# Gate vectors turned by TensorE, and a rearranged last head group, in an adaptive-layernorm transformer block

**Profile.** The page is one execution under the profiler, slowest core; times in us unless marked ns, Lnnn a source line. Parts: engine busy times, 40 slices in busy tenths (PEclk is TensorE's granted clock), DMA queues, the critical chain, the costliest instruction groups (busy, mean ns, idle before and its releaser), DMA issues.

```text
span 664.8 us, 9889 instructions; the slowest of 8 cores (644.8 to 664.8 us)
## 1 busy us (share of the span) xinstructions
PE 592.4 (89%) x3884; PEld 384.5 (58%) x3884; DVE 459.9 (69%) x761; ACT 275.2 (41%) x513; POOL 305.8 (46%) x169
## 2 busy tenths in 40 slices
PE   2268899979799999999999999995999799979997
PEld 2157797959567645445454544443444456858885
DVE  4699896454478676787868788783687983685353
ACT  1316634632200254555555565552556143362200
POOL 1128739543373355465646746463267353621000
PEclk8589999989889999999999999998699799989999
DMA  7996626334567122426152242514007514620010
GB/s 219 311 338 239 222 91 204 105 120 128 154 165 152 65 80 82 96 64 128 42 120 64 77 83 90 104 64 34 1 33 241 156 67 172 211 77 1 33 60 35
DMA packets 82162, 78.53 MB, mean 118 GB/s; under 512 B 57506, under 2 KB 64034, under 8 KB 81444
## 3 DMA queue, kind: packets, MB, share of 16 engines
q1 hardware_dynamic: 82116, 77.91, 41.1%
HBM read 66.81 MB, written 9.97 MB: 115 GB/s over the span
## 4 chain that ended last, share of the span: by engine, by line
PE 66%; DMA 11%; DVE 9%; POOL 5%; SPq 5%; ACT 3%; issue 1%; ACTq 0%; DVEq 0%
PE ps L1607 14%; PE ps L1624 10%; PE ps L1581 10%; PE ps L1551 9%; PE ps L1777 9%; PE ps L1638 5%; DMA xb<-in_x 3%; PE ps L1661 2%; DMA stage_g<-in_wT 2%; PE ps L1564 2%; POOL hT L800 2%; POOL w L922 2%; DMA qst<-shift_row 2%; DMA stage_e<-in_wmodT 2%; PE ps L1585 1%
## 5 line engine op out<-in xcount | busy, mean ns | idle before, releaser
L1290 DVE TENSOR_REDUCE maxp<-ps 128x1 f32<-128x512 f32 (+2 forms) x320 | 182.0, 602 | 86.5 <-PE ps L1581 56.2
L1088 ACT ACTIVATE probs<-ps 128x512 f32<-128x512 f32 (+1 forms) x320 | 162.2, 533 | 157.7 <-PE ps L1610 79.9
L906 POOL TENSOR_TENSOR probs<-probs,probs 128x1920 f32<-128x1920 f32 (+3 forms) x64 | 158.0, 2474 | 125.6 <-ACT probs L1088 110.5
L1607 PE MATMUL ps<-qst,kst 98*128 98x512 f32 (+1 forms) x320 | 138.1, 438 | 10.9 <-DMA qst<-shift_row 7.7
L1581 PE MATMUL ps<-kst,qst 96*128 96x512 f32 (+2 forms) x320 | 124.9, 408 | 5.9 <-DVE maxp L1290 3.5
L1607 PEld LDWEIGHTS ps<-qst,kst 98*128 98x128 f32 x320 | 61.4, 193 | 86.0 <-ACT probs L1088 54.1
L1624 PE MATMUL ps<-probs,v 128*32 128x512 f32 (+15 forms) x1024 | 86.1, 409 | 0.0
L800 POOL TENSOR_TENSOR hT<-hf,hT 128x512 fp32r<-128x512 f32 x32 | 50.5, 1588 | 46.1 <-ACT hT L954 45.9
L1581 PEld LDWEIGHTS ps<-kst,qst 96*128 96x128 f32 x320 | 63.8, 200 | 10.6 <-DVE maxp L1290 4.7
L1551 PE MATMUL ps<-hT,wk 128*128 128x512 f32 x192 | 50.8, 415 | 10.5 <-POOL hT L800 8.8
L1551 PE MATMUL ps<-hT_own,wq 128*128 128x512 f32 x192 | 54.8, 428 | 5.2 <-POOL hT_own L817 4.7
(11 more groups left out here) (127 smaller groups left out, 678.5 us busy)
## 6 DMA issues: line engine op xcount, KB each, us to landing
stage_l<-in_wmodT SPq DMA_DIRECT2D x25, 512.0 KB, 3.9
stage<-in_wmodT SPq DMA_DIRECT2D x16, 512.0 KB, 17.4
kst<-k_scratch SPq DMA_DIRECT2D x21, 256.0 KB, 4.8
qst<-q_scratch SPq DMA_DIRECT2D x21, 256.0 KB, 4.7
xa<-in_x SPq DMA_DIRECT2D x4, 1024.0 KB, 8.2
k_scratch<-qhl SPq DMA_DIRECT2D x8, 512.0 KB, 4.8
stage_q<-in_wq SPq DMA_DIRECT2D x4, 1024.0 KB, 7.9
stage_g<-in_wo SPq DMA_DIRECT2D x8, 512.0 KB, 4.5
```

The lines of the kernel that those rows point to most:

```text
L906: nc.gpsimd.tensor_tensor(both, both, probs[second % PB][:, 2 * j + 1:NT, :, :], ALU.add).then_inc(pair_added, 1)
L1088: nc.scalar.activation(probs[tile % PB][:, u0:u1, :, :].rearrange("p u h r -> p (u h r)"), s_exp[:, n % 2, 0:(u1 - u0) * P], ACT.Exp, scal ...
L1290: nc.vector.tensor_reduce(maxp[:, g % 2, u, t0 // ROUND_TILES:t0 // ROUND_TILES + 1], s_max[:, r % RING_BUFS, 0:(t1 - t0) * P], AX.X, ALU. ...
L1607: ins = nc.tensor.matmul(s_exp[:, n % 2, 0:(u1 - u0) * P], kst[i][0:3 * D + 2, k * P:(k + 1) * P], qst[i][0:3 * D + 2, u0:u1, :], start=Tr ...
```

**Timings so far.**

| what | value |
|---|---|
| median of three executions | 666.32 us (661.13, 666.32, 721.06) |
| the profiled execution | 667.12 us, span of its slowest core (core 1) 664.8 us |
| spans of cores 0 to 7 | 644.8, 664.8, 651.6, 659.1, 662.9, 654.2, 645.3, 652.1 us |
| busy of 664.8 us: TensorE / VectorE / ScalarE / GpSimd | 592.4 / 459.9 / 275.2 / 305.8 us |
| core 1, 460 to 470 us (group 6): TensorE busy, granted clock | 5.52 us of 10, 0.50 |
| core 1, 470 to 480 us: the same | 10.00 us of 10, 0.68 |
| core 1, 515 to 520 us (group 7): the same | 0.72 us of 5, 0.73 |
| core 1, 450 to 470 us: DMA | mean 28 GB/s, 1598 of 1759 packets under 512 B |
| core 4: its longest wait in group 6, TensorE for ScalarE | 3.3 us |
| gate stores issued, cores 0, 1, 3, 4, 6 | 450.9, 468.2, 453.8, 463.8, 453.0 us |

**Computes.**

```
mod = (silu(c) @ wmod)                      # (2, 6 * 1024): sa, ca, ga, sb, cb, gb
ga, gb = (2 * (g >= 0) - 1) * maximum(|g|, 0.25)      # the two gate vectors
h = layernorm(x) * (1 + ca) + sa
x = x + ga * attention(h)                   # 32 heads, 8 KV heads, causal, T = 2048, then @ Wo
h = layernorm(x) * (1 + cb) + sb
x = x + gb * (h @ W.T + b + routed low-rank term(h))
```

**Patch.** The gate store is no longer issued in group 6 from the columns of `mod`. At step 2 of group 7 TensorE transposes the two gates into PSUM, at step 4 VectorE copies them to `gate_rows`, and one DMA stores them by rows; the first output product now waits for that copy. The first three `wo` rows are loaded at the end of group 6, ahead of group 7's shift rows, and split at steps 0, 2 and 12 of group 7 in place of 8, 13 and 18 (the high part; the low part a step later). Late rows: two in group 0 where there were none, six in group 7 in place of eight.

```diff
-LATE_STEPS = [()] + [(18, 25, 32)] * 5 + [(18, 28)] + [(0, 2, 4, 6, 11, 16, 21, 26)]
+LATE_STEPS = [(24, 30)] + [(18, 25, 32)] * 5 + [(18, 28)] + [(4, 7, 10, 14, 18, 22)]
+GATES_AT = (2 * KB, 5 * KB)
+WO_SPLIT = [(HKV - 1) * NS + s for s in (0, 2, 12, 16, 25, 30)]
+GATES_STEP = (HKV - 1) * NS + 2
...
+        gate_rows = small("gate_rows", [KB, 2, P])
...
-                    if g == GATES_GROUP:
-                        sp.wait_ge(mod_final, 2)
-                        for gi, first in enumerate((2 * KB, 5 * KB)):
-                            sp.dma_start(GATES[gi, :].rearrange("(k p) -> p k", p=P),
-                                         mod[:, first:first + KB], allow_slow_non_contiguous=True).then_inc(gates_out, 16)
-                    if g == HKV - 1:
-                        sp.wait_ge(max_scores, LAST_USE[HKV - 1] + 1)
+                    late = [j + len(LATE_HOMES) for j in range(LATE_BEFORE[g], LATE_BEFORE[g + 1]) if j + len(LATE_HOMES) < LATE]
+                    for j in late[:2]:
+                        load_late(j)
+                    if g == HKV - 2:
                         for i in range(F_STAGE):
                             load_piece_g(i)
-                    late = [...]
-                    for j in late[:4]:
-                        load_late(j)
                     if g == HKV - 1:
                         load_piece_g(F_STAGE)
-                        for j in late[4:]:
-                            load_late(j)
+                    for j in late[2:]:
+                        load_late(j)
+                sp.wait_ge(gates_copied, 1)
+                sp.dma_start(GATES[:, :].rearrange("g (k p) -> k g p", p=P), gate_rows[:, :, :]).then_inc(gates_out, 16)
...
-                    for i, at_step in enumerate(WO_STEP):
-                        if n == at_step - 4:
+                    if n == GATES_STEP + 2:
+                        dve.wait_ge(gates_turned, 1)
+                        nc.vector.tensor_copy(gate_rows[:, :, :], s_max[0:KB, 0, 0:2 * P].rearrange("k (g p) -> k g p", p=P)).then_inc(gates_copied, 1)
+                    for i, at_step in enumerate(WO_SPLIT):
+                        if n == at_step:
                             weight_high_g(i)
-                        if n == at_step - 3:
+                        if n == at_step + 1:
                             weight_low_g(i)
...
+                def turn_gates():
+                    pe.wait_ge(max_taken, len(RING))
+                    pe.wait_ge(mod_final, 2)
+                    for gi, first in enumerate(GATES_AT):
+                        ins = nc.tensor.transpose(s_max[0:KB, 0, gi * P:(gi + 1) * P], mod[:, first:first + KB], ident[:, :])
+                    ins.then_inc(gates_turned, 1)
...
                     if (k, tiles) == WO_EARLY[0]:
-                        pe.wait_ge(max_taken, len(RING))
+                        pe.wait_ge(gates_copied, 1)
...
+                    if n == GATES_STEP:
+                        turn_gates()
```

More of the change, by code:

```diff
@@ L426, in program @@
         mod_final = sem("mod_final")
+        gates_turned = sem("gates_turned")
+        gates_copied = sem("gates_copied")
         gates_out = sem("gates_out")
@@ L732, in _ @@
                         load_k(g + NST - 1, slice(0, T), loaded[(g + NST - 1) % NST])
-                    if g == GATES_GROUP:
-                        sp.wait_ge(mod_final, 2)
-                        for gi, first in enumerate((2 * KB, 5 * KB)):
-                            sp.dma_start(GATES[gi, :].rearrange("(k p) -> p k", p=P),
-                                         mod[:, first:first + KB], allow_slow_non_contiguous=True).then_inc(gates_out, 16)
-                    if g == HKV - 1:
-                        sp.wait_ge(max_scores, LAST_USE[HKV - 1] + 1)
+                    late = [j + len(LATE_HOMES) for j in range(LATE_BEFORE[g], LATE_BEFORE[g + 1]) if j + len(LATE_HOMES) < LATE]
+                    for j in late[:2]:
+                        load_late(j)
+                    if g == HKV - 2:
                         for i in range(F_STAGE):
                             load_piece_g(i)
-                    late = [j + len(LATE_HOMES) for j in range(LATE_BEFORE[g], LATE_BEFORE[g + 1]) if j + len(LATE_HOMES) < LATE]
-                    for j in late[:4]:
-                        load_late(j)
                     if g == HKV - 1:
                         load_piece_g(F_STAGE)
-                        for j in late[4:]:
-                            load_late(j)
+                    for j in late[2:]:
+                        load_late(j)
+                sp.wait_ge(gates_copied, 1)
+                sp.dma_start(GATES[:, :].rearrange("g (k p) -> k g p", p=P), gate_rows[:, :, :]).then_inc(gates_out, 16)
                 sp.dma_start(extra[:, :, 0:RMAX], rows(io["aT"])).then_inc(consts_in, 16)
@@ L756, in _ @@
                 sp.wait_ge(scores_ready, ALL_STEPS)
-                sp.wait_ge(gates_out, 16 * 2)
+                sp.wait_ge(gates_out, 16)
                 for j in range(2):
@@ L1274, in final_gates @@
                     dve.wait_ge(mod_out, LEAD + 2 * KB)
-                    for first in (2 * KB, 5 * KB):
+                    for first in GATES_AT:
                         gate = mod[:, first:first + KB]
```

**Forecast.** The prediction took TensorE to bound the head groups, so a term counts if it leaves TensorE idle. Its sum was 666.3 - 6.4 - 4 + 2 = about 658 us; likeliest 657.5, range 649 to 665.

**Outcome.** Run time went down by 1.1%.

Twenty executions of each kernel were timed. The ratio of the changed kernel to the one before is 0.9888, with a 95% interval of 0.9844 to 0.9933: about 7.5 us of 666 were won (0.0112 x 666.48), with the interval 4.5 to 10.4 us. The lowest times are 653.21 and 659.78 us. The profiled execution took 661.45 us, against 667.12.

What follows compares the result with a forecast made beforehand.

Steps and rivals of the forecast that it cites:

- within 2%: Whole kernel: the changed time lies within 2% of the time before, chance 0.7; faster by over 2% 0.25, slower 0.05.
- the gain of the store: Group 6: if element-wise gate stores are the disturbance, storing whole runs of 128 elements gains the slowest core 3 to 5 us, counted as 4.
- The hole at step 12: Last group: TensorE waits for the first wo row's split; splitting sooner with two late rows fewer gives 4.2 + 2.2 = 6.4 us.
- The queue ahead of the last shift rows: Before group 7: three wo loads queued ahead make the shift rows land near 507 us, losing 1 to 2 us.
- strongest way to the other side: Same queue: with slow wo loads TensorE would stand 8 us, then have a low clock for 4 us, giving 670 us.
- The two rows in group 0: First group: the two late rows there, with two transposes and one copy, cost TensorE under 1 us.

**Why the prediction was right, and where its terms were off.**

The forecast was 657.5 us with a range of 649 to 665, and "within 2%" as the likeliest case. Measured: 0.9888 of 666.48, which is 659.0. The range held that time, though the plain median of all twenty executions, 665.75, lies just above it. The mechanisms named were at work, but two of the losses were priced too low and the gain of the store probably too low as well. That the sum came so near is in part luck.

**The main cause** of the measured gain is that the gate vectors are no longer stored element by element. The time from group 6's shift rows to group 7's fell from a mean of 41.1 us over the cores (49.8 in the worst) to 37.1 in every core. With the row-wise store alone put into the old kernel it was 37.1 in all eight cores; with the old store alone put back into the new kernel it was 39.1 to 47.5 in three cores; with the old store made four times in the old kernel it was 48.3 to 66.3 in all eight, and the kernel took 697.05 us.

The forecast had this step: the disturbance seen on the slowest core comes from the small packets of all cores' stores. That a core is held up by stores of others is borne out by core 1, which waited 7.7 us for its shift rows before it had issued a store of its own; but how the cores' clocks lie to each other is not in the trace. One reading behind the step was wrong: the small packets that the forecast saw on core 1's engines, 1,598 in 450 to 470 us, were not there during the wait. Only 48 of its 201 packets were under 512 B; the other 1,550 or so belong to core 1's own store, issued after the wait.

The forecast priced the step at 4 us, and 4.0 us is the mean. The time is that of the slowest core, so a stall that strikes few cores counts for more. The forecast gave core 4, the second slowest, only its longest wait of 3.3 us; its group 6 was 6.3 us too long. An estimate from the one profiled execution of the old kernel: with each core's excess over 37.1 us in group 6 taken off its span, the slowest is core 4 with 656.6 us in place of core 1 with 664.8, a gain of 8.2 us. The times don't confirm such a gain. In the executions fit to compare, the old kernel with the store by rows alone took 663.20 and 667.02 us, where the old kernel itself took 658.70 and 662.90 on the same chip. The changed kernel with the old store put back alone took 668.91 and 675.79, more than the changed kernel's 653.21 to 661.81; but they were not timed side by side, and in the first of the two the slowest core lost more in group 0 (49.2 us for 42.7) than in group 6 (39.1 for 37.1). So what the store does to group 6 is shown, and its share of the 7.5 us is inferred.

**The hole at step 12.** In the last head group of the old kernel TensorE stood until the first row of `wo` had been split. The forecast gave 4.2 us of standing and 2.2 us of slow products behind it, 6.4 in all, to be won by splitting sooner and with two late rows fewer in the group. With these changes, and the `wo` loads out of the way of the shift rows, the last stretch (from group 7's shift rows to the load of `x_own`) took 48.3 us in place of 55.2, so they are worth 6.9 us together. This step was right.

**The queue ahead of the last shift rows.** The step of the forecast that failed in size is that the three `wo` loads queued ahead of group 7's shift rows make them land near 507 us, so that 1 to 2 us are lost. The wait was 2.3 to 3.2 us in all eight cores. The forecast had the rows landed 5.4 us after their issue; on core 4 TensorE could go on 6.6 us after it. Behind the wait TensorE ran at half clock for some eight microseconds, which the forecast left out although it counted the same thing for the hole. Issuing the three loads about ten steps sooner took the half clock away and all but 0.7 us of the wait, and was worth 53.6 - 48.3 = 5.3 us. So of the 6.9 us only 1.6 were kept. The forecast's strongest way to the other side, 8 us of waiting at this same queue, named the right place, but the loads were not that slow. The Trainium skill, "DMA: Bandwidth & Descriptors", section "Queues, rings and completion order", says that on each DMA engine the descriptors of a queue are taken in ring order. The traces agree: the shift rows landed 5.3 us after their issue on core 0 with the loads ahead, and 2.4 us on core 1 with the loads issued sooner (each the median of two transfers).

**The two rows in group 0.** The forecast's step that the two late rows moved into group 0, the transposes and the copy cost TensorE under 1 us failed. It counted VectorE's work and not when the row lands. On the worst core VectorE stood 2.13 us for a row and then took 3.23 us for it, TensorE stood 3.66 us for VectorE, and then the clock was at half: 8.6 us more in that core's group 0, 2.2 in the mean. With the rows taken at steps 28 and 32 in place of 24 and 30, groups 0 and 1 together took 81.2 us in all cores, what they had taken without any row.

**The sum over the cores' means:** -4.0 (store) - 6.9 (early splits, fewer late rows) + 5.3 (queue) + 2.2 (group 0) + 0.1 (group 1) = -3.3 us, and the mean of the eight spans fell by 3.3 us too, from 654.4 to 651.0. This is of one profiled execution each. The ratio says 7.5 us for the slowest core; that the rest is the difference between the mean and the slowest core is inferred, not shown.

**What to carry to other kernels.**

Store a vector that lies across partitions by rows (one transpose on TensorE, one copy), not by elements: here a store of 8 KB made the group around it up to 12.7 us longer, also on a core that had not issued its own. A load moved forward must be placed by what it now stands in front of in its queue; a few steps more of lead can be worth as much as the stall that it was meant to remove. A short wait of TensorE is to be priced with the half clock behind it (here a wait of 2.3 to 3.2 us cost 5.3 us), and work added to another engine by the time when its data lands. Where the time is that of the slowest core, price a stall by what it does to the slowest and the second slowest core, not by its mean.

**What was unexpected of the hardware.**

- A store of 8 KB in all per core, written by elements, seems to disturb a core that has not issued its own: core 1's DMA engines were busy at mostly 3 to 47 GB/s over some 8 us, with 201 packets. With the old store put back into the changed kernel, core 1's engines were nearly idle instead, and its shift rows still landed only 10.3 us after their issue. How the cores' clocks lie to each other isn't in the trace, so that other cores' stores fell at that moment is inferred from the dose and from the removal, not read.
- With the store made four times in the old kernel, the time from group 0's shift rows to the load of `x_own` was 357.9 to 359.3 us in all eight cores, where the kernel before had 325.1 to 338.1: the cores lost about the same time each, though in different places (48.3 to 66.3 us in group 6, 58.7 to 76.8 in the last stretch).
- In group 6 ScalarE and VectorE of core 4 of the old kernel stood together for 5.08 and 3.83 us with a releaser that the profile only calls remote. What they waited for stays open.
- The same work on a late row took VectorE 1.2 us in most places and 3.2 us on the stalled core of group 0, where a GpSimd pass of 2.62 us ran beside it; that GpSimd is the cause was not tried.
